# Order of scores and extra units in a slot of TensorE's queue

## What was changed

TensorE's queue takes the scores of a slot before the extra units of the slot, and no longer after them. The queues of the other engines stay as they were.

```diff
             def slots(now, some, scores=True):
                 for n in some:
-                    extras(now, n)
                     if scores:
                         score_step(now, n)
+                    extras(now, n)
                     if n >= T_LAG or not now.first:
                         transpose_step(now, n - T_LAG)
```

## What the kernel has to compute

```python
a1 = _attn(q, k1, v1, causal=True)     # keys and values from a latent of 32
a2 = _attn(q, ks, vs, causal=False)    # 32 chosen tokens
a3 = _attn(q, kw, vw, causal=True)     # keys and values straight from x
out = g[:, 0] * a1 + g[:, 1] * a2 + g[:, 2] * a3
...
x = x + 0.5 * _L0_ffn_ref(_layernorm(x, axis=-1), ...)
x = x + _L0_attn_ref(_layernorm(x, axis=-1), ...)
x = x + 0.5 * _L0_ffn_ref(_layernorm(x, axis=-1), ...)
```

## Baseline

| what | us |
|---|---|
| median of 3 runs (lowest, highest) | 1631.17 (1629.53, 1633.3) |
| the profiled execution's own time | 1631.37 |
| its span | 1629.6 |
| TensorE, matmuls busy | 1565.3 (96%) |
| GpSimd busy | 1332.7 (82%) |
| VectorE busy | 1246.5 (76%) |
| ScalarE busy | 976.0 (60%) |

### Profiler output for the unedited kernel

One profiled execution on the slowest core, in us unless ns is written; L12 is line 12 of the kernel. 1 busy time (PEld: TensorE's weight loads), 2 busy tenths in 40 slices (PEclk: granted clock), 3 DMA queues, 4 the chain that ended last, 5 costly groups with the idle time before them and its releaser, 6 DMA issues.

```text
span 1629.6 us, 31029 instructions
## 1 busy us (share of the span) xinstructions
PE 1565.3 (96%) x10038; PEld 1006.4 (62%) x10038; DVE 1246.5 (76%) x3374; ACT 976.0 (60%) x2968; POOL 1332.7 (82%) x1257
## 2 busy tenths in 40 slices
PE   4889999999999999999999999999999999999995
PEld 2456666666666666666666666666666666666663
DVE  4678787788778787777868878678877879777763
ACT  2356665665656666566656666566666666556662
POOL 1578898888888898887988889888888888888883
PEclk9799999999999999999999999999999999999997
DMA  2322122212322213211222212221232221322220
GB/s 68 105 64 59 47 75 73 59 45 57 86 56 54 59 51 87 58 49 52 75 69 53 58 46 73 76 59 44 59 82 54 59 59 48 84 77 55 66 54 7
DMA packets 78911, 100.30 MB, mean 62 GB/s; under 512 B 19360, under 2 KB 37024, under 8 KB 78752
## 3 DMA queue, kind: packets, MB, share of 16 engines
q1 hardware_dynamic: 77200, 97.36, 22.6%
q10 hardware_dynamic: 1552, 0.95, 0.2%
HBM read 27.99 MB, written 2.10 MB: 18 GB/s over the span
## 4 chain that ended last, share of the span: by engine, by line
PE 72%; DVE 18%; POOL 6%; issue 2%; ACT 1%; DMA 1%; SPq 0%; POOLq 0%; DVEq 0%; ACTq 0%
PE bank L593 26%; PE bank L614 12%; PE bank L500 9%; PE bank L625 8%; PE bank L496 7%; POOL probs L989 5%; DVE negmax L1280 3%; PE bank L598 2%; DVE probs_t L1294 2%; DVE negmax L1275 2%; PE bank L636 2%; PE bank L718 1%; PE bank L490 1%; DVE p L1265 1%; PE bank L526 1%
## 5 line engine op out<-in xcount | busy, mean ns | idle before, releaser
L989 POOL TENSOR_SCALAR probs<-probs,linv 128x256 f32<-128x256 f32 (+3 forms) x1024 | 1117.7, 1103 | 227.1 <-DVE linv L1303 221.7
L797 ACT ACTIVATE probs<-bank,negmax 128x256 f32<-128x256 f32 (+3 forms) x1024 | 533.7, 526 | 515.6 <-DVE negmax L1280 407.8
L593 PE MATMUL bank<-heads 96*128 96x128 f32 (+3 forms) x2048 | 671.3, 440 | 1.9 <-issue 1.9
L1280 DVE TENSOR_REDUCE negmax<-bank 128x1 f32<-128x128 f32 (+2 forms) x768 | 366.6, 504 | 163.3 <-PE bank L601 99.3
L593 PEld LDWEIGHTS bank<-heads 96*128 96x128 f32 x2048 | 319.9, 191 | 169.0 <-issue 140.6
L614 PEld LDWEIGHTS bank<-ident,probs 128*128 128x128 f32 x2560 | 288.4, 141 | 170.9 <-issue 126.5
L614 PE MATMUL bank<-ident,probs 128*128 128x128 f32 x2560 | 385.6, 273 | 7.9 <-ACT probs_t L812 3.2
L797 ACT ACTIVATION_READ_ACCUMULATOR probs<-bank,negmax 128x1 f32 x1024 | 203.3, 199 | 0.0
L1294 DVE COPY probs_t<-bank 128x512 f32<-128x512 f32 (+2 forms) x384 | 179.2, 494 | 1.7 <-PE bank L614 1.7
L812 ACT ACTIVATE probs_t<-bank 128x128 f32<-128x128 f32 (+2 forms) x384 | 159.4, 453 | 1.8 <-PE bank L614 1.8
L1275 DVE TENSOR_REDUCE negmax<-bank 128x2 f32<-128x512 f32 x128 | 87.7, 686 | 57.7 <-PE bank L598 57.5
(11 more groups left out here) (163 smaller groups left out, 1828.4 us busy)
## 6 DMA issues: line engine op xcount, KB each, us to landing
heads<-heads SPq DMA_DIRECT2D x768, 64.0 KB, 2.0
wcs_s<-in_wc SPq DMA_DIRECT2D x32, 256.0 KB, 2.8
wcw_s<-in_wc SPq DMA_DIRECT2D x32, 256.0 KB, 2.7
heads<-k_out SPq DMA_DIRECT2D x128, 64.0 KB, 2.0
wq_s<-in_wq SPq DMA_DIRECT2D x32, 144.0 KB, 2.5
heads<-m_ck SPq DMA_DIRECT2D x32, 128.0 KB, 2.0
x_all<-in_x SPq DMA_DIRECT2D x8, 256.0 KB, 4.2
wp_s<-in_wp SPq DMA_DIRECT2D x32, 64.0 KB, 2.0
```

Source lines behind the costliest of these rows:

```text
L593: pe.matmul(o[:, at:at + w], qh[:, h * T + qt * 128:h * T + w], (k1h, kwh)[a][:, h * T:h * T + w], start=(at == 0), stop=False)
L797: m = act.activation(probs[:, p + at:p + at + w], s_bank[S_BANK[n]][:, at:at + w], ACT.Exp, bias=negmax[:, r:r + 1], accum_out=lsum[:, i:i ...
L989: m = pool.tensor_scalar(cols, cols, linv[:, i + j:i + j + 1], None, ALU.mult)
L1280: m = dve.tensor_reduce(negmax[:, r:r + 1], src[:, at:at + w], axis=AX.X, op=ALU.max, negate=True)
```

## Expected

The prediction took TensorE to bound the kernel, so only its waits could change. From 1631 us, plus 9 and 6 us of new stalls, minus 8 us of vanished waits, it expected about 1638 us, between 1621 and 1660.

## Timing with the edit

Change in run time: +1.8%.

The changed kernel takes 1661.28 us (median of four runs, 1658.43 to 1661.34) beside 1630.72 us for the kernel before on the same chip: a ratio of 1.0181, with a 95% interval of 1.0163 to 1.0199. That is 30.6 us slower. The forecast was 1638 us with an upper bound of 1660. The mean granted clock of TensorE was 0.984 in both profiles.

A forecast was written before the change was run, and what follows sets the result against it.

The forecast's parts named there:

- TensorE bounds the kernel and only its waits can change: Whole kernel: TensorE busy 1565.3 of 1629.6 us, no multiplication added or removed, so only its waits could vanish or appear.
- extra units and transposes would win about 8 us: Waits for ScalarE, 6.6 us at an extra unit and 3.2 us at transposes: about 8 us expected back.
- products, maxima and exponentials would come about 0.98 us later: Slots 0, 1, 9 and 11: unit ends about 0.98 us later, and so do the products, maxima and exponentials behind it.
- the place with least room is slot 5: Slot 5 reuses step 3's bank with 0.28 us of room; its stalls were to cost about 9 us.
- the 0.3 us forecast: Slot 5: estimated stall per iteration, in 31 iterations, about 9 us.
- gaps on VectorE would take up part of the delay: Gaps on VectorE and ScalarE were to absorb part of the 0.98 us delay, leaving 0.3 us of stall in slot 5.
- the term of 6 us: Slots where VectorE also has the work of another batch: about 6 us more of stall.
- the 7 us of the sum: Whole kernel: net slowdown from 9 us and 6 us of new stalls less 8 us of vanished waits.

## Afterwards

### Why the prediction was wrong

The main cause of the 30.6 us is VectorE's lateness in slots 8 to 11. There VectorE has extra work in four slots on end; in three of them (8, 9 and 11) it reads an extra unit of the same slot, a product which TensorE now delivers after the scores, and VectorE's queue keeps the maxima behind that work. With the old order back in slots 8 to 15 alone the kernel took 1629.09 us, no more than before; with TensorE's new order everywhere, but VectorE taking the maxima first in slots 8 to 11, it took 1641.32 us, so that change of VectorE's queue alone gives back 20.8 of the 30.6 us.

Below, the time that a place loses is counted by the starts of TensorE's instructions: the distance of each to the one before it, beyond what such a pair usually takes, summed over 30 of the 32 iterations. By this count the scores and transposes of slots 8 to 15 lost 5.7 us in the kernel before and 44.0 us in the changed one. VectorE's new order was not run with TensorE's old one, but so little is lost there that it could hardly have gained much of the 20.8 us by itself.

Most of the rest lies at slot 15, whose scores reuse the bank of step 13: with the maxima first in slots 8 to 11 they still lost 18.8 us, part of which was made up by waits that vanished elsewhere. Moving the unit of slot 15 behind its scores, and nothing else, made the kernel before 5.9 us slower.

Point by point:

- That TensorE bounds the kernel and only its waits can change was right: the usual distances between its instructions sum to 1337 us in both orders, and what comes on top rose from 112.9 to 140.9 us.
- That extra units and transposes would win about 8 us was half right. The units' wait of 6.6 us for ScalarE's reading of a bank vanished. The transposes' wait for ScalarE's move, counted as a gain of 3.2 us, rose to 13.9 us, of which 9.1 us in slot 12 and 3.1 us in slot 14. I had reasoned that a transpose stands one unit further behind its scores, but it waits for the bank that ScalarE empties behind its exponentials, and those had become later. With VectorE's maxima first in slots 8 to 11 the loss of slot 12 by the starts fell from 12.6 to 0.1 us.
- That products, maxima and exponentials would come about 0.98 us later in a slot whose unit VectorE reads was right for slot 0, with 0.96 us. But the slots named for it (0, 1, 9 and 11) left out slot 8, where VectorE now stood idle for 21.5 us in all in front of the unit it reads, and before not at all.
- **That the place with least room is slot 5 was the step that failed.** It rested on one slot of one iteration, with 0.28 us. Over 30 iterations slot 5 had 1.34 us on average and slot 15 had 0.80 us, though both reuse a bank after two steps. Slot 5 is that short in one of the four groups of heads only: there it lost 0.33 us a time, close to the 0.3 us forecast, but in 7 iterations and not in 31, which makes 2.4 us against 9 us. Slot 15, which the sum did not have, lost 23.0 us. The change takes a unit of 0.86 us from ahead of slot 15's scores, but it also puts the unit of slot 13 between the scores of step 13 and those of step 15, so TensorE's own work from the one to the other stayed nearly as long (3.94 us before, 3.74 us after, by usual distances). What grew is the time from the start of step 13's scores to the end of its exponentials: 3.30 us before, 4.63 us after.
- That gaps on VectorE would take up part of the delay was wrong where VectorE has none: in the stretch from slot 9 to slot 15 of one iteration VectorE was busy 11.82 of 11.91 us (12.22 of 12.57 us in the same stretch of the kernel before), and at slot 13 the maxima began 1.67 us after the scores on average instead of 0.45 us. It was right in the two iterations in which VectorE has no work for another sequence in slots 12 and 13: there they began after 0.04 us.
- That slots in which VectorE also has the work of another batch would cost more was right, but the term of 6 us was too small. The scores of slot 15 lost 0.70 us an iteration in the first group of heads and 1.12 us in the third; in the last sequence, where these two groups have no such work in slots 12 and 13, they lost 0.12 us. By this comparison the work makes about 10 us of the 23.0 us in these two groups alone (an estimate: 6 times 0.58 and 7 times 1.00 us). The transposes of slot 12 do not depend on it: in the first group they lost 0.53 us with the work and without.

The direction, slower, was forecast; the size was more than four times the 7 us of the sum. What stays open is how the 23.0 us at slot 15 divide: they were 13.1 us with only slot 15 changed, 18.8 us with the maxima first in slots 8 to 11, and 15.4 us with slots 9 and 11 in the old order, so that none of these causes alone accounts for them, and no run took VectorE's work for another sequence out of slots 12 and 13. Nor does their removal give them back: with slot 15 alone in the old order, the loss there fell to 1.9 us and the time by about 13 us only, since transposes and scores further on began to wait for GpSimd and for transfers.

### What to carry to other kernels

When one engine's order in a slot is changed, lay the queues of the engines that feed on it beside it: a queue that takes work in turn and keeps the old order will sit idle at its head while the work that now comes first lies ready behind. For every buffer that is reused, list the room (end of the last reader to the next write) in each slot over many iterations, and subtract both what the writer moves forward and what the reader moves back; one slot of one iteration, as here, picks the wrong one. Look also for iterations that lack a piece of the reader's work: what they do not lose is a first measure of what that piece costs. A wait that is taken away at one place of a loop whose later engines also run late comes back at the next buffer, so the gain of a fix is read from the time and not from the wait that it removes.

### What the runs showed that was not expected

With the bank order changed so that the short reuse fell behind a long unit (the weighted sum of slot 16, 2.36 us), 23.0 us of wait at slot 15 became 8.9 us at the scores of slot 18, 5.8 us at its transposes and 5.9 us at the next iteration's first scores, and the kernel took 1654.81 us, 22.4 us more than the kernel before. I had expected that much room to swallow it.
